# Attention scores as 32-row array tiles on transposed queries and keys, with the negated maxima in a free column of the queries

### What does this kernel compute?

```python
q = (query @ Wq.T).reshape(B, T, H, D).transpose(0, 2, 1, 3)      # H = 16, D = 8
k = (key @ Wk.T).reshape(B, T, H, D).transpose(0, 2, 1, 3)
v = (value @ Wv.T).reshape(B, T, H, D).transpose(0, 2, 1, 3)
att = jax.nn.softmax(jnp.einsum('bhqd,bhkd->bhqk', q, k) * scale, axis=-1)
y = jnp.einsum('bhqk,bhkd->bhqd', att, v)
...
x = x + _L0_xattn_ref(_layernorm(x, axis=-1), ctx_1024, ctx_1024, ...)
x = x + _L0_ffn_ref(_layernorm(x, axis=-1), ...)
x = x + _L1_xattn_ref(_layernorm(x, axis=-1), ctx_1024, ...)   # layer norm of q and k heads, RoPE on q
x = x + _L1_ffn_ref(_layernorm(x, axis=-1), ...)
```

### What does the change do?

The heads are reordered in the weights so that block j of four heads holds one head for each 32-row quarter. KD becomes KT, the plain transpose of the keys, moved by one copy. Both orientations of the scores are matmuls on one quarter of the array's rows: 24 rows against 128 columns for the maxima, 32 rows for the shifted scores; the two kinds alternate and belong to different quarters and banks. The maxima go into the fourth of a head's four 8-wide slots, whose key counterpart is 1; so, once a sequence's maxima are there, its queries are transposed again (`step_qm`) through SIDE[0] and ScalarE copies them over QT. The bf16 matmuls, the VectorE transposes of the maxima and one of the four part products (low times low) are gone. The low parts are computed once instead of twice. Waits and times for the use of SIDE[0] are new.

```diff
-        KD = sb("KD", [128, GROUP, TILES, 4, S], F32R)
+        KT = sb("KT", [128, GROUP, TILES, S], F32R)
-        MT = sb("MT", [128, GROUP, S], BF16)
...
+        COMBOS, MAX_ROW = 3, 3
+
+        def hi_parts(s, w):
+
+            return QK4[:, s, w, :, 0:2 + w:1 + w, :].bitcast(F32R)
+
+        def lo_part(s, w):
+
+            return QK4[:, s, w, :, 2 - w, :].bitcast(F32R)
+
+        def heads_block(s, w, j):
+
+            return QK4[:, s, w, 4 * j:4 * j + 4].rearrange("p h a d -> p (h a d)")
...
             for n in range(UNITS if has_next else UNITS + TILES + LAG):
-                if (n + 2) % TILES == 0 and of(n + 2):
-                    group, unit = of(n + 2)
-                    step_mt(group, unit // TILES)
-
                 step_scores(of(n + AHEAD), of(n))
                 if of(n - LAG):
                     step_pv(*of(n - LAG))
@@ -388,17 +386,20 @@
                 if of(through):
                     group, unit = of(through)
                     (step_o, step_on, step_out, step_add)[phase](group, unit // TILES)
+                if (n + 2) % TILES == 0 and of(n + 2):
+                    group, unit = of(n + 2)
+                    step_qm(group, unit // TILES)
...
-        WHEN = ({"stats": 0, "var": 0, "xh": 1, "xt": 3, "project": (3, 4, 5, 6), "lo": (3, 4, 5, 7),
-                 "turn": (7, 10, 14, 17), "move1": (7, 11, 14, 17), "move2": (8, 12, 15, 18)},
+        WHEN = ({"stats": 0, "var": 0, "xh": 1, "xt": 3, "project": (3, 5, 7, 12), "lo": (3, 5, 8, 13),
+                 "turn": (8, 10, 14, 17), "move1": (8, 11, 14, 17)},
                 {"stats": 0, "var": 0, "xh": 1, "xt": 2, "project": (3, 4, 4, 5), "sum": (3, 4, 4, 5), "newton": 6,
                  "scale_k": 6, "scale_q": 6, "rope1": 6, "rope2": 6, "hi": (6, 9, 10, 12), "lo": (6, 9, 11, 13), "rest1": 7,
-                 "rest2": 7, "turn": (8, 10, 13, 16), "move1": (8, 11, 14, 17), "move2": (8, 11, 14, 18)})
+                 "rest2": 7, "turn": (8, 10, 13, 16), "move1": (8, 11, 14, 17)})
...
+            for w in range(2):
+                nc.gpsimd.memset(QK4[:, :, w, :, MAX_ROW, :], 0.0).then_inc(fills, 1)
...
                         if s == 1:
                             k_moved(GROUP * g)
-                        if s >= 2:
-                            wait_taken(GROUP * g + s - 1)
+                        if s == 2:
+                            wait_taken(GROUP * g + 1)
+                            if layer == 0:
+                                qm_moved(GROUP * g - 1)
+                        if s == 3 and layer == 0:
+                            k_moved(GROUP * g + 2)
+                        elif s == 3:
+                            wait_taken(GROUP * g + 2)
...
                         if s == 0:
-                            wait_taken(GROUP * g + GROUP)
+                            wait_taken(GROUP * g + (3 if layer == 0 else 4))
+                            qm_moved(GROUP * g - 1)
                         else:
                             pe.wait_ge(L.q_sb, GROUP * g + s)
                             k_moved(GROUP * g + s)
+                        if s == 1:
+                            qm_moved(GROUP * g)
+                        if s == (2 if layer == 0 else 3):
+                            qm_moved(GROUP * g + 1)
+                        if s == 2 and layer == 0:
+                            wait_taken(GROUP * g + 4)
+                        if layer == 0 and isinstance(g, int) and g + s == 0:
+                            pe.wait_ge(fills, 5)
                         for w, ready in ((0, L.q_ps), (1, L.k_ps)):
-                            for t in range(TILES):
-                                i = nc.tensor.transpose(bank[SIDE[w]][:, t * S:(t + 1) * S],
-                                                        QK4[:, s, w, 4 * t:4 * t + 4].rearrange("p h a d -> p (h a d)"), ident[:])
+                            for j in range(TILES):
+                                i = nc.tensor.transpose(bank[SIDE[w]][:, j * S:(j + 1) * S], heads_block(s, w, j), ident[:])
                             i.then_inc(ready, 1)
...
-                        nc.tensor.matmul(bank[S_BANK[n % 2]][:], QT[:, s, t, :], KD[:, s, t].rearrange("p j k -> p (j k)"),
-                                         start=True, stop=True).then_inc(L.s_ps, 1)
                     if shifted:
-                        g, n = shifted
-                        s, t = divmod(n, TILES)
-                        dst = bank[ST_BANK[n % 2]]
-                        wait(pe, L.exp_done, UNITS * g + n - len(ST_BANK) + 1)
-                        if t == 0:
-                            pe.wait_ge(L.mt_sb, GROUP * g + s + 1)
-                        for j in range(4):
-                            nc.tensor.matmul(dst[:, j * S:(j + 1) * S], sel[:, 4 * t + j, :], MT[:, s, :],
-                                             start=(j == 0), stop=False, skip_group_check=True)
-                        for j in range(4):
-                            i = nc.tensor.matmul(dst[:, j * S:(j + 1) * S], KD[:, s, t, j, :], QT[:, s, t, :],
-                                                 start=False, stop=True, skip_group_check=True)
-                        i.then_inc(L.st_ps, 1)
+                        h, m = shifted
+                        z, y = divmod(m, TILES)
+                        wait(pe, L.exp_done, UNITS * h + m - len(ST_BANK) + 1)
+                        if y == 0:
+                            pe.wait_ge(L.qm_sb, GROUP * h + z + 1)
+                    for j in range(TILES):
+                        block = slice(j * S, (j + 1) * S)
+                        if unit:
+                            r = slice(32 * t, 32 * t + COMBOS * D)
+                            i = nc.tensor.matmul(bank[S_BANK[n % 2]][:, block], QT[r, s, j, :], KT[r, s, j, :],
+                                                 start=True, stop=True, tile_position=(32 * t, 0))
+                            if j == TILES - 1:
+                                i.then_inc(L.s_ps, 1)
+                        if shifted:
+                            r = slice(32 * y, 32 * y + 32)
+                            i = nc.tensor.matmul(bank[ST_BANK[m % 2]][:, block], KT[r, z, j, :], QT[r, z, j, :],
+                                                 start=True, stop=True, tile_position=(32 * y, 0))
+                            if j == TILES - 1:
+                                i.then_inc(L.st_ps, 1)
+
+                def step_qm(g, s):
+
+                    pe.wait_ge(L.max_done, UNITS * g + TILES * (s + 1))
+                    if s == 0:
+                        pe.wait_ge(L.q_sb, GROUP * g + (2 if layer == 0 else 3))
+                    elif s == 1:
+                        pe.wait_ge(L.q_sb, GROUP * g + 4)
+                    elif isinstance(g, int) and g == GROUPS - 1:
+                        qm_moved(GROUP * g + s)
+                    elif s == 2:
+                        wait_taken(GROUP * (g + 1) + (1 if layer == 0 else 3))
+                    else:
+                        pe.wait_ge(L.q_sb, GROUP * (g + 1) + 1)
+                    for j in range(TILES):
+                        i = nc.tensor.transpose(bank[SIDE[0]][:, j * S:(j + 1) * S], heads_block(s, 0, j), ident[:])
+                    i.then_inc(L.qm_ps, 1)
...
-                    i = nc.scalar.copy(parts(s, w, 0), twice(src[w]))
+                    i = nc.scalar.copy(hi_parts(s, w), twice(src[w]))
...
-                        nc.scalar.copy(*k_block(s, 0))
-                        nc.scalar.copy(*k_block(s, 1))
-
-                    def move2(s):
-                        nc.scalar.copy(*k_block(s, 2))
-                        nc.scalar.copy(*k_block(s, 3)).then_inc(L.k_sb, 1)
-
-                    steps = dict(xt=xt, project=project, move1=move1, move2=move2)
+                        nc.scalar.copy(KT[:, s].rearrange("p t k -> p (t k)"), bank[SIDE[1]][:]).then_inc(L.k_sb, 1)
...
+                    act.wait_ge(L.qm_ps, GROUP * g + s + 1)
+                    nc.scalar.copy(QT[:, s].rearrange("p t q -> p (t q)"), bank[SIDE[0]][:]).then_inc(L.qm_sb, 1)
...
-                    i = V_.tensor_tensor(parts(s, w, 1), twice(src[w]), QK4[:, s, w, :, 0:1, :].broadcast_to([128, H, 2, D]),
-                                         ALU.subtract)
+                    i = V_.tensor_tensor(lo_part(s, w), src[w].rearrange("p (h d) -> p h d", d=D), QK4[:, s, w, :, 0, :], ALU.subtract)
...
-                        V_.tensor_reduce(negm[:, s, 4 * t:4 * t + 4], bank[S_BANK[n % 2]][:].rearrange("p (j k) -> p j k", j=4),
+                        V_.tensor_reduce(QK4[:, s, 0, t:H:TILES, MAX_ROW, 0].bitcast(F32R), bank[S_BANK[n % 2]][:].rearrange("p (j k) -> p j k", j=4),
                                          AX, ALU.max, negate=True).then_inc(L.max_done, 1)
-
-                def step_mt(g, s):
-
-                    dve.wait_ge(L.max_done, UNITS * g + TILES * (s + 1))
-                    wait(dve, L.st_ps, UNITS * g + TILES * (s - GROUP + 1))
```

(96 more changed lines are left out.)

### Where does the old version spend its time?

How to read it: one execution, slowest core, us unless ns; L and a number is a source line. 1 busy time by engine, 2 the same in 40 slices (tenths; PEclk the granted TensorE clock), 3 DMA queues, 4 the chain that set the end, 5 groups by cost and what they waited for, 6 DMA issues and landing times.

```text
span 579.6 us, 10979 instructions
## 1 busy us (share of the span) xinstructions
PE 477.7 (82%) x3850; PEld 385.9 (67%) x3850; DVE 424.9 (73%) x1150; ACT 298.9 (52%) x693; POOL 144.6 (25%) x135
## 2 busy tenths in 40 slices
PE   1699989899598886695996996899678988999687
PEld 1377767667476765474774775777577777887676
DVE  7486765666965888878778778787488898884644
ACT  1566866767642223654654664675445726538230
POOL 5100100000620031233033033010262633634500
PEclk9889999999787978597897897899888999999898
DMA  6400000000000000000000000000000000000000
GB/s 197 165 2 20 1 17 4 2 18 0 1 1 2 1 14 6 0 2 19 1 2 19 3 0 0 0 1 1 2 1 0 1 2 18 2 2 17 1 17 21
DMA packets 6090, 8.41 MB, mean 15 GB/s; under 512 B 2081, under 2 KB 3745, under 8 KB 5921
## 3 DMA queue, kind: packets, MB, share of 16 engines
q1 hardware_dynamic: 6048, 7.87, 4.1%
HBM read 6.82 MB, written 1.05 MB: 14 GB/s over the span
## 4 chain that ended last, share of the span: by engine, by line
PE 42%; DVE 31%; issue 15%; ACT 6%; POOL 4%; DVEq 0%; POOLq 0%; ACTq 0%
PE bank L699 5%; PE bank L671 4%; PE bank L710 4%; PE bank L867 4%; PE bank L686 3%; DVE negm L1260 3%; DVE XH L1143 3%; PE bank L696 3%; PE bank L719 2%; DVE TH L1556 2%; DVE QK L1154 2%; PE bank L811 2%; PE bank L813 2%; PE bank L812 2%; DVE wide L1440 2%
## 5 line engine op out<-in xcount | busy, mean ns | idle before, releaser
L1260 DVE TENSOR_REDUCE negm<-bank 128x4 bf16<-128x512 f32 x128 | 87.3, 687 | 26.9 <-PE bank L686 25.6
L970 ACT ACTIVATE P<-bank 128x512 f32<-128x512 f32 x128 | 76.6, 598 | 57.9 <-PE bank L699 54.9
L699 PE MATMUL bank<-QT,KD 128*128 128x128 f32 x512 | 85.8, 292 | 0.0
L686 PE MATMUL bank<-KD,QT 128*128 128x512 f32 x128 | 68.1, 538 | 18.4 <-DVE QT L1170 11.1
L699 PEld LDWEIGHTS bank<-QT,KD 128*128 128x128 f32 x512 | 71.0, 201 | 0.0
L710 PE MATMUL bank<-P,V 128*32 128x128 f32 x1024 | 56.1, 292 | 0.4
L696 PE MATMUL bank<-MT,sel 128*128 128x128 bf16 x512 | 52.5, 227 | 0.0
L671 PE MATMUL bank<-ident,QK 128*128 128x128 f32 x256 | 43.6, 327 | 10.3 <-issue 5.0
L811 PE MATMUL bank<-wqkv_hi,QK 128*128 128x384 f32 x128 | 48.8, 381 | 3.5 <-DVE wide L1438 3.1
L671 PEld LDWEIGHTS bank<-ident,QK 128*128 128x128 f32 x256 | 37.2, 172 | 13.9 <-DVE QK L1154 7.2
L812 PE MATMUL bank<-wqkv_lo,QK 128*128 128x384 f32 x128 | 45.5, 355 | 0.0
(11 more groups left out here) (196 smaller groups left out, 1034.4 us busy)
## 6 DMA issues: line engine op xcount, KB each, us to landing
CT<-ctx_dram SPq DMA_DIRECT2D x8, 256.0 KB, 3.1
wide<-wqkv_dram SPq DMA_DIRECT2D x1, 1536.0 KB, 6.6
X<-x_dram SPq DMA_DIRECT2D x4, 256.0 KB, 5.3
out_dram<-X SPq DMA_DIRECT2D x4, 256.0 KB, 2.0
wmo<-wmo_dram SPq DMA_DIRECT2D x1, 512.0 KB, 7.0
wkv<-wkv_dram SPq DMA_DIRECT2D x2, 128.0 KB, 3.2
w_int<-wg_dram SPq DMA_DIRECT2D x1, 192.0 KB, 5.4
w_int<-wu_dram SPq DMA_DIRECT2D x1, 192.0 KB, 5.1
```

What stands on the lines that cost most here:

```text
L686: nc.tensor.matmul(bank[S_BANK[n % 2]][:], QT[:, s, t, :], KD[:, s, t].rearrange("p j k -> p (j k)"), start=True, stop=True).then_inc(L.s_ ...
L699: i = nc.tensor.matmul(dst[:, j * S:(j + 1) * S], KD[:, s, t, j, :], QT[:, s, t, :], start=False, stop=True, skip_group_check=True)
L970: nc.scalar.activation(P[:, n % PRING, :], bank[ST_BANK[n % 2]][:], ACT.Exp, scale=SCORE_SCALE)\
L1260: V_.tensor_reduce(negm[:, s, 4 * t:4 * t + 4], bank[S_BANK[n % 2]][:].rearrange("p (j k) -> p j k", j=4), AX, ALU.max, negate=True).then_ ...
```

### How long did it take before?

| | before |
|---|---|
| device time, median of 3 (range) | 578.13 us (577.75 to 581.72) |
| profiled execution: time, span | 581.42 us, 579.6 us |
| mean granted TensorE clock | 0.906 |
| busy: PE, PEld, DVE, ACT, POOL | 477.7, 385.9, 424.9, 298.9, 144.6 us |
| chain that ended last: PE, DVE, issue, ACT, POOL | 42%, 31%, 15%, 6%, 4% |

### Did it help?

Slower: a run takes 20.6% more time than it did.

| | before | after |
|---|---|---|
| device time, median (range) | 578.43 us (577.75 to 581.72, 4 runs) | 698.75 us (697.57 to 698.92, 4 runs) |
| span of the profiled execution | 579.6 us | 697.1 us |
| mean granted TensorE clock | 0.906 | 0.661 |
| busy: PE, PEld, DVE, ACT | 477.7, 385.9, 424.9, 298.9 us | 593.6, 457.2, 388.7, 265.8 us |
| first attention, first to last output matmul | 52.57 to 180.17: 127.6 us | 53.15 to 239.74: 186.6 us |

The change is slower: ratio 1.2062, 95% interval 1.2014 to 1.211. The two attentions hold 59.0 and 51.8 us of the 117.5 us by which the span grew. An interval compares the faster executions of each kernel alone, since now and then one execution of a kernel comes out some per cent longer, as the 669.4 us further down.

A forecast was written before the change was run, and what follows sets the result against it. TensorE was taken to bound the first attention, VectorE parts of the second. Gains of 20 and 19 us sum to 39; less 7 us for waits, shared bank and clock, that gives 546 us, 80% between 518 and 582.

The forecast's parts named there:

- the one on the clock: First attention: TensorE sets the pace at full clock, new matmuls priced at that clock's durations; 20 us gain.
- 7 us off the gain: Whole kernel: 7 us deducted for earlier waits on the last maximum, the shared side bank and clock lost while waiting.
- neighbouring matmuls on different rows of the array overlap: Score step: loads and matmuls of two row quarters overlap, so eight matmuls take 0.5 us, not 0.90.
- The gain of that overlap: Score step on TensorE: 0.5 us instead of 0.93 a unit, 0.43 less, 1.7 us a sequence.
- a sequence at 1.3 us less: TensorE, per sequence: 1.7 us saved on scores, 0.44 given back to the second query transposition, net 1.3.
- not 20: First attention: the net 1.3 us a sequence over 16 sequences, 20 us on the path.
- The way to the other side: Both attentions: no overlap, extra transposes, lost clock, waits on the shared bank; about 592 us; slower by over 1%: 0.15.
- the work I said: Per sequence: VectorE loses four transposes and half the low-part subtraction, about 1.2 us; ScalarE loses three copies, gains one.
- The 19 us that I put on the second attention: Second attention: TensorE's and VectorE's shares shrink alike, about 1.2 us for each of 16 sequences, 19 us.

The follow-up runs named there:

- the 669.4 us further down: Longest of four executions of the changed kernel with one extra matmul of 128 rows and 512 columns per unit; median 629.1 us.

### Why was the prediction wrong?

**The main cause.** The change makes the kernel slower because the chip grants TensorE only 1.2 GHz for nearly all of the two attentions once the score matmuls use 24 and 32 of the array's 128 rows. Between 100 and 120 us the granted clock (1.00 is 2.4 GHz, 0.50 is 1.2 GHz) is 0.50, where it was 1.00, with TensorE busy 19.2 of 20 us. Every matmul of the attentions pays, not only the changed ones: the eight transpositions of a sequence's queries and keys went from 1.04 to 1.94 us. The first attention grew by 59.0 us and the second by 51.8, out of 117.5.

Four runs show it. The kernel before with nothing but the rows of its score matmuls cut to 32 took 764.6 us in its one run, against 580.1, at a clock of 0.50 between 100 and 120 us where it had been 1.00. The changed kernel with a useless matmul of 128 rows and 512 columns added to every unit took 629.1 us, 70 us less than without it; with that matmul on 24 rows it took 744.1 us in one run, so what helped was neither the added matmul nor its columns but its rows. And the changed kernel with its score matmuls on all 128 rows was back at 1.00 in the first attention, where a group of four sequences took 37.3 us instead of 55.1, with all its new waits in place.

Of the clock gate the Trainium skill, "TensorE: Matmul & The Clock Gate", section "Part 1: The HAM clock gate", says that the low clock is the default and that activity of the array releases it, and takes idle gaps as what brings it back. The two levels agree with this case, 0.50 and 1.00. That gaps are what to look for does not: here TensorE was busy 153.1 of the 160 us from 40 to 200 us, and the clock was 0.50 all along.

**Point by point.**

- The forecast was 546 us, within 518 to 582; it came out at 698.75. The step that failed is the one on the clock. I priced the new matmuls by durations at full clock and assumed the clock of the first attention would stay at 1.00. For a clock that falls, late maxima and the shared bank together I took 7 us off the gain, and I had the clock fall where TensorE waits more. The clock was at half with TensorE busy 19.2 of 20 us. Measured, a group of four sequences takes 55.1 us at half clock; with the same order of work and the score matmuls on 64 rows it took 34.8 us at full clock.
- I said that neighbouring matmuls on different rows of the array overlap, and that was right. They start in pairs, 0.21 us apart at half clock and 0.11 us at full.
- The gain of that overlap was mis-sized. I put the eight matmuls at 0.5 us in place of 0.93, and a sequence at 1.3 us less. At full clock the score step, up to the product with the values, was 0.60 us in place of 1.10, both with the score matmuls on 64 rows and with those of the change on 24 and 32 rows, in the run with the dense matmul added: somewhat more than I had said. But with 64 rows its first matmul came 0.41 us after the start of the output matmuls in place of 0.25, and TensorE's idle time in a group rose from 3.1 to 4.4 us. A group gained 2.0 us (34.8 against 36.7), 0.5 us a sequence. My estimate from this one group is some 8 us for the first attention, and not 20. The change as it stands, with nothing added, never ran at full clock in an attention for long.
- On these 0.16 us at the entry to the score step, the Trainium skill, "TensorEngine Tiling (Array Packing)", section "Key Properties", says that a change of the tiling mode drains TensorE. The traces agree. In the kernel before, the weights of the 512-column matmul were loaded under the matmul ahead of it, and the gap was 0.25 us. The changed kernel with its score matmuls on all rows, in the same order of work, also had 0.25 us; with them on 64 rows it had 0.41.
- The way to the other side that I named had the wrong mechanism first, tiles that do not overlap, with lost clock as an aside: the 14 us that it adds to 578 are the second transpositions of both attentions, and the clock has no term in it. Its 592 us was 107 us short. A halved clock over a stage that is bound by TensorE could have been priced from the page before: it had 18.5 of 20 us busy there, so almost the whole stage is at stake.
- VectorE and ScalarE did lose the work I said (VectorE's busy time 424.9 to 388.7 us, ScalarE's 298.9 to 265.8). With TensorE setting the pace at half clock, this did not shorten the kernel. The 19 us that I put on the second attention for it are not shown by any run, since in none was the second attention at full clock throughout.

**What stays open.** In the second attention all rows were not enough. There VectorE's work between two groups leaves TensorE idle (in the kernel before TensorE did nothing from 266 to 268 us, and VectorE was busy 17.0 of 20 us from 260 to 280), and the clock falls also in the kernel before: it was 0.50 from 266 to 272 us and again in part of 276 to 280, and 1.00 from 280. With all rows it stayed at 0.50 from 276 to 320 us, though TensorE was busy 38.9 of these 44 us. A dense matmul more in every unit brought the second attention from 180.2 to 163.1 us and its mean clock from 0.69 to 0.86. So the clock holds that stage up too, but what exactly the kernel before had that brings it back sooner (the bf16 matmuls, the 512 columns at once) was not separated. Nor was it separated how much of what remains (163.1 us against 140.6) is due to the clock, how much to the added matmuls and how much to the new order and the shared bank. How few rows are still enough is open too: 64 rows were seen at both clocks.

### What carries over to other kernels?

Before cutting the rows that the matmuls use in a stage that TensorE bounds (what cutting their columns or number does was left open here), ask what the stage takes at half the clock, and give that a chance of its own: in this kernel TensorE's busy share did not tell which clock it got (19.2 of 20 us at 0.50, 18.5 at 1.00). When such a change comes out slower, compare the granted clock and the duration of a matmul that was not changed, and then try one dense matmul too many: if the kernel gets faster, the clock is the cause.

### What did the runs show of the hardware?

- In the changed kernel the granted clock was 0.50 from 40 to 240 us without a break. TensorE was busy 153.1 of the first 160 us of that.
- With the same instructions, the run on 64 rows was at 0.50 up to about 88 us and then at 1.00; two sequences took 28.0 us at the one and 18.1 us at the other. Its times spread more (619.1 to 635.7 us) than those of the changed kernel (697.57 to 698.92 us).
- The clock record can be wrong: the run with the extra matmul on 24 rows shows 1.00 from 20 to 280 us while eight transpositions took 1.94 us, as at 0.50 elsewhere, and 1.06 us at 1.00 in the run on 64 rows. Of the four executions of the changed kernel, one recorded a mean clock of 0.831 at 698.92 us, and another 0.661 at 698.91 us.
- Matmuls in different row quarters or halves of the array, writing to different banks, start within 0.01 us of each other, loads included; the pairs come 0.11 us apart at full clock and 0.21 us at half.
- The entry into a step of matmuls on 64 rows, behind one on all 128, cost 0.16 us more at full clock than into the same step on all rows (0.41 against 0.25 us from start to start). Leaving it cost nothing that shows: 0.20 us from its last score matmul to the product with the values, 0.21 with all rows.
